# Two SiLU gates computed whole by ScalarE, an expert sum as a chain, and a reordered beginning of each image

**Profile.** How to read it: one execution, slowest core, us unless ns; L and a number is a source line. 1 busy time by engine, 2 the same in 40 slices (tenths; PEclk the granted TensorE clock), 3 DMA queues, 4 the chain that set the end, 5 groups by cost and what they waited for, 6 DMA issues and landing times.

```text
span 9304.4 us, 203706 instructions
## 1 busy us (share of the span) xinstructions
PE 7641.9 (82%) x58428; PEld 4734.3 (51%) x58428; DVE 8049.0 (87%) x14655; ACT 5104.6 (55%) x12218; POOL 1489.2 (16%) x2378
## 2 busy tenths in 40 slices
PE   5888778887788877888778887788877888778887
PEld 3655345553455534655345553455534655355553
DVE  6999679996799967999679996799967999679996
ACT  5666246652566525665256652566525665256652
POOL 1111111111111121111211112111121110211102
PEclk9999899998899989999899998899988999899998
DMA  1000000000000000000000000000000000000000
GB/s 36 2 2 9 22 15 2 2 9 23 14 2 2 9 24 14 2 2 9 24 14 2 2 9 25 13 2 2 10 25 12 2 2 12 23 12 2 2 13 23
DMA packets 153927, 101.29 MB, mean 11 GB/s; under 512 B 102529, under 2 KB 137097, under 8 KB 150793
## 3 DMA queue, kind: packets, MB, share of 16 engines
q1 hardware_dynamic: 153096, 93.07, 3.4%
HBM read 67.40 MB, written 25.62 MB: 10 GB/s over the span
## 4 chain that ended last, share of the span: by engine, by line
DVE 49%; issue 27%; PE 17%; DVEq 4%; ACT 2%; POOL 0%; ACTq 0%; SPq 0%; DMA 0%; POOLq 0%
DVE arena L1204 12%; DVE mix L1276 5%; DVE wide L1245 4%; DVE arena L1215 4%; DVE xd L1263 3%; DVE wide L1243 3%; DVE zg L1299 3%; PE px L745 3%; DVE state L1282 2%; PE pd L830 2%; DVE gm L1260 2%; DVE arena L1339 2%; PE px L503 1%; DVE mix L1516 1%; DVE mix L1166 1%
## 5 line engine op out<-in xcount | busy, mean ns | idle before, releaser
L1204 DVE SCALAR_TENSOR_TENSOR arena<-pre,conv_w,arena 128x256 f32<-128x256 f32 x4752 | 2160.9, 509 | 37.2 <-ACT arena L917 32.9
L439 POOL TENSOR_TENSOR arena<-state,dec 128x128 f32<-128x128 f32 x1024 | 508.8, 505 | 5762.1 <-DVE state L1282 5285.7
L982 ACT ACTIVATE ebuf<-pd 128x1024 f32<-128x1024 f32 x1032 | 1054.6, 1022 | 496.0 <-DVE mix L1276 496.0
L1276 DVE SCALAR_TENSOR_TENSOR mix<-ebuf,gm 128x1024 f32<-128x1024 f32 x1024 | 1247.6, 1218 | 0.0
L536 PE MATMUL px<-ust,w_in 128*128 128x256 f32 x3216 | 886.6, 387 | 0.0
L662 PE MATMUL pyy<-mix,xd 128*32 128x128 f32 x16384 | 660.7, 279 | 227.4 <-DVE mix L1276 227.3
L581 PE MATMUL pd<-shared,cum 128*128 128x512 bf16 x2064 | 621.0, 383 | 155.1 <-DMA shared<-cum_dram 155.1
L1263 DVE TENSOR_TENSOR xd<-pt,wd 128x512 f32<-128x512 f32 x1024 | 697.3, 681 | 0.0
L536 PEld LDWEIGHTS px<-ust,w_in 128*128 128x128 f32 x3216 | 620.8, 194 | 87.4 <-issue 0.4
L662 PEld LDWEIGHTS pyy<-mix,xd 128*32 128x32 f32 x16384 | 385.7, 109 | 520.4 <-DVE mix L1276 361.9
L977 ACT ACTIVATE btok<-pt 128x64 f32<-128x64 f32 x1032 | 219.5, 213 | 738.1 <-PE pt L593 738.0
(11 more groups left out here) (255 smaller groups left out, 15464.9 us busy)
## 6 DMA issues: line engine op xcount, KB each, us to landing
arena<-in_x SPq DMA_DIRECT2D x9, 2048.0 KB, 9.1
shared<-cum_dram SPq DMA_DIRECT2D x1032, 6.0 KB
zg<-in_x SPq DMA_DIRECT2D x64, 256.0 KB, 2.9
out<-br SPq DMA_DIRECT2D x128, 128.0 KB, 1.7
shared<-pairs_dram SPq DMA_DIRECT2D x8, 1024.0 KB, 5.2
power_dram<-power SPq DMA_DIRECT2D x512, 1.0 KB
cum_dram<-cum SPq DMA_DIRECT2D x24, 192.0 KB, 2.1
shared<-local_dram SPq DMA_DIRECT2D x8, 576.0 KB, 3.4
```

What stands on the lines that cost most here:

```text
L982: af(ebuf[:].rearrange("c h t -> c (h t)"), pd[:], ACT.Exp).then_inc(ebuf_ready, 1)
L1204: ins = v.scalar_tensor_tensor(o, pre[k % 2][:, t, r:r + UT], conv_w[:, i, t, r:r + 1], o, ALU.mult, ALU.add)
L1276: v.scalar_tensor_tensor(mix[j][:], ebuf[:], 1.0, gm[j][:].unsqueeze(1).broadcast_to([P, NH, P]), ALU.min, ALU.mult).then_inc(mix_ready, 1)
```

**Old kernel.**

| what | value |
|---|---|
| time, median of 3 | 9296.41 us (9294.48 to 9303.95) |
| the profiled execution's own time | 9306.26 us |
| its span | 9304.4 us |
| busy share of the span | VectorE 87%, PE 82%, ScalarE 55%, GpSimd 16% |
| mean granted TensorE clock | 0.949 of full speed; 1.00 in the loop of units from 130 to 885 us |
| busy from 2460 to 3210 us (750 us, loop of units of the third image) | DVE 729.57, PE 657.93, ACT 508.83, POOL 116.11 us |
| SiLU's VectorE half for the convolution, L1215 | 520 times, 952 ns |
| SiLU's VectorE half for z, L1299 | one per unit, 0.69 us |
| beginning of the third image | first memset at 2362.44 us, first mix of the loop at 2445.34 us |
| in it: last piece of the running sums (ACT L903) to the first exponential of the loop (ACT L982) | 2430.80 to 2442.18 us |
| expert stage | VectorE starts L1516 on px at 2295.41, 2301.49 and 2307.57 us: two tiles in 6.08 us |

**Computes.**

```python
# one scan (four per image); DIN=256, DS=64, NH=8 heads of HD=32, 4 conv taps
zxbcdt = u @ Wi
z, xBC, dt = ...                       # 256, 384 and 8 columns
xBC = jax.nn.silu(causal_conv(xBC, cw))          # first gate
xh, Bm, Cm = ...                       # 256, 64, 64 columns of xBC
dt = jax.nn.softplus(dt + dtb)
dA = jnp.exp(dt * -jnp.exp(Alog))
h  = dA * h + (dt * x) B^T ;  y = h C            # scan over tokens
y  = (y + Dp * xh) * jax.nn.silu(z)              # second gate
y  = y * lax.rsqrt(mean(y * y) + 1e-5) * nw ;  return y @ Wo
# layer 1, experts: E=8, K=2
expert_out = einsum('bnd,edc->bnec', x, expert_w) + expert_b
out = sum over the top 2 of  p_k * expert_out[k]
```

**Change tried.**

- In the loop of units ScalarE computes SiLU whole for z and for the convolution. VectorE's two closing operations are gone, and ScalarE's order is new: both exponentials and the square come first, then the two SiLUs and the copy of C.
- In the expert stage ScalarE scales expert 0 out of PSUM, and VectorE adds the other seven in a chain of 128x128 operations; GpSimd takes no part.
- At the beginning of an image the first two convolutions go ahead of the step sizes, the second half's softplus is cut in two around the first half's running sums, and the splitting goes by pairs of cuts.

```diff
@@ ScalarE, loop of units @@
-                        copy_bc(k + 2, (k + 2) % NBR, b, x + k + 2, v_ + k + 2)
+                        copy_bc(k + 2, (k + 2) % NBR, b, x + k + 2, x + k + 2)
                         copy_tokens(1, n, m + 1, a_ + 2 * k + 1)
                         decay_exp(m + 1, a_ + 2 * k + 1)
-                        copy_c(k + 1, v_ + k + 1)
+                        if k > 0 or not head:
+                            square(k - 1, n - 1)
+                        copy_tokens(0, n + 1, m + 2, a_ + 2 * k + 2)
+                        decay_exp(m + 2, a_ + 2 * k + 2)
                         act.wait_ge(z_mm, HEAD + n + 1)
                         act.wait_ge(y4_ready, HEAD + n - 1)
-                        af(zg[k % 2][:].rearrange("c j d -> c (j d)"), pz[:], ACT.Tanh, scale=0.5).then_inc(tz_ready, 1)
-                        copy_tokens(0, n + 1, m + 2, a_ + 2 * k + 2)
-                        decay_exp(m + 2, a_ + 2 * k + 2)
-                        copy_x(k + 3, (k + 3) % NBR, xl_ + k + 3, x + k + 3, v_ + k + 3,
-                               (k - 1, n - 1) if k > 0 or not head else None)
-                        conv_tanh(k + 2, x + k + 2, v_ + k + 2)
+                        af(zg[k % 2][:].rearrange("c j d -> c (j d)"), pz[:], ACT.Silu).then_inc(zg_ready, 1)
+                        copy_x(k + 3, (k + 3) % NBR, xl_ + k + 3, x + k + 3, x + k + 3)
+                        conv_silu(k + 2, x + k + 2, n + 2)
+                        copy_c(k + 2, x + k + 2)
@@ new, in place of conv_tanh @@
+            def conv_silu(k, xn, n):
+                act.wait_ge(acc_ready, HEAD + xn + 1)
+                act.wait_ge(y_mm, HEAD + 2 * n - 2)
+                act.wait_ge(ct_ready, HEAD + xn - 1)
+                af(xbc[k % 2].rearrange("c t n -> c (t n)"), acc[k % 2].rearrange("c t n -> c (t n)"), ACT.Silu,
+                   scale=2.0).then_inc(xbc_ready, 1)
@@ VectorE, loop of units @@
                         mix_pairs(0, m, a_ + 2 * k)
-                        silu(k + 1, b, v_ + k + 1, m, n)
-
                         for t in range(XT):
                             convolve(k + 2, (k + 2) % NBR, b, x + k + 2, 1, t)
                         scale_tokens(k, 1, m + 1, a_ + 2 * k + 1)
                         mix_pairs(1, m + 1, a_ + 2 * k + 1)
                         update_state(i, 0, m)
-                        dve.wait_ge(tz_ready, HEAD + n + 1)
-                        v.scalar_tensor_tensor(zg[k % 2][:].rearrange("c j d -> c (j d)"),
-                                               zg[k % 2][:].rearrange("c j d -> c (j d)"), 1.0, pz[:],
-                                               ALU.add, ALU.mult).then_inc(zg_ready, 1)
@@ expert stage: VectorE @@
-                def weigh(h, e, s):
...
+                def weigh(h, e):
+                    dve.wait_ge(first_ready, e + 1)
+                    for r in range(1, NE):
+                        if r > 1:
+                            dve.wait_ge(chain_step, e * (NE - 2) + r - 1)
+                        ins = v.scalar_tensor_tensor(expert_sum[h], (px, pd)[h][:, r * P:(r + 1) * P], gate_row[h][:, r:r + 1],
+                                                     expert_sum[h], ALU.mult, ALU.add)
+                        ins.then_inc(chain_step if r < NE - 1 else weighed, 1)
@@ expert stage: ScalarE @@
+                def copy_tile(h, e, s):
+                    act.wait_ge(expert_mm, HEAD + e - 1)
...
+                    af(xst[h], brf[1][:, cols], ACT.Copy).then_inc(xst_ready, 1)
+                    act.wait_ge(weighed, HEAD + e - 1)
...
+                    af(gate_row[h], gate, ACT.Copy).then_inc(row_copied, 1)
+
+                def weigh_first(h, e):
+                    act.wait_ge(expert_mm, HEAD + e + 1)
+                    act.wait_ge(comb_mm, HEAD + e - 1)
+                    act.wait_ge(row_copied, e + 1)
+                    af(expert_sum[h], (px, pd)[h][:, 0:P], ACT.Copy, scale=gate_row[h][:, 0:1]).then_inc(first_ready, 1)
@@ beginning of an image: VectorE @@
-                for half in range(2):
-                    step_bias(half, b)
-                softplus(0, b)
-                softplus(1, b)
-                for half in range(2):
-                    scale_factors(half, b)
-                    for cut in (2 * half, 2 * half + 1):
-                        split_sums(cut, b)
                 for r in range(1, TAPS):
                     for t in range(XT):
                         convolve(0, 0, b, b * CONVS, r, t)
-                silu(0, b, b * SILUS, b * (NG * NBR * 2), b * (NG * NBR))
                 for r in range(1, TAPS):
                     for t in range(XT):
                         convolve(1, 1, b, b * CONVS + 1, r, t)
+                step_bias(0, b)
+                softplus(0, b, 0, len(LOG1P))
+                step_bias(1, b)
+                softplus(1, b, 0, len(LOG1P) // 2)
+                scale_factors(0, b)
+                split_sums((0, 1), b)
+                softplus(1, b, len(LOG1P) // 2, len(LOG1P))
+                scale_factors(1, b)
+                split_sums((2, 3), b)
```

More of the change, by code:

```diff
@@ L144, in hybrid_kernel @@
         cum = sb("cum", [P, L + UT], BF16)
+        lower = sb("lower", [P, 1])
         sums = sb("sums", [P, 8])
@@ L172, in hybrid_kernel @@
                .rearrange("c (s e) -> c s e", e=NE) for i in range(4)]
-        half_sum = [y4[i][:].rearrange("c j (e n) -> c (j e) n", n=P) for i in range(2)]
-        quarter_sum = [y.rearrange("c (e n) -> c e n", n=P) for y in (inside[:, 0, :], inside[:, 1, :])]
+        expert_sum = [y4[i][:, 0, 0:P] for i in range(2)]
+        gate_row = [y4[i][:, 1, 0:NE] for i in range(2)]
         C = slice(DS, P)
@@ L234, in hybrid_kernel @@
         skip_made = sem("skip_made")
+        past_cleared, lower_set = sem("past_cleared"), sem("lower_set")
         sums_dve, sums_step = sem("sums_dve"), sem("sums_step")
@@ L239, in hybrid_kernel @@
             ("mean_mm", "var_mm", "kv_mm", "q_mm", "expert_mm", "comb_mm"))
[L241 to L244, removed]
+        dt_exp, bc_copied, ct_ready, btok_ready = (sem(n) for n in
+            ("dt_exp", "bc_copied", "ct_ready", "btok_ready"))
+        gm_ready, ebuf_ready, squared, branch_copied = (sem(n) for n in
+            ("gm_ready", "ebuf_ready", "squared", "branch_copied"))
         proj_copied, squares_ready, rstd_ready, k_ready, q_ready, xst_ready = (sem(n) for n in
             ("proj_copied", "squares_ready", "rstd_ready", "k_ready", "q_ready", "xst_ready"))
-        ln_ready, half_ready, quarter_ready, x_copied, x_tap0, bc_tap0 = (sem(n) for n in
-            ("ln_ready", "half_ready", "quarter_ready", "x_copied", "x_tap0", "bc_tap0"))
+        ln_ready, first_ready, x_copied, x_tap0, bc_tap0 = (sem(n) for n in
+            ("ln_ready", "first_ready", "x_copied", "x_tap0", "bc_tap0"))
         dtx_ready, lna_ready, cum_ready, acc_ready, xbc_ready, mix_ready = (sem(n) for n in
@@ L384, in _ @@
         def _(pool):
-            head_start(pool, (staged, hd_ready, half_ready))
+            head_start(pool, (staged, hd_ready))
             pool.memset(ones[:], 1.0)
@@ L470, in _ @@
                             pool.wait_ge(local_mm, (b + 1) * LOCAL_PE)
+                            pool.wait_ge(xp_ready, (b + 1) * SLABS + s2)
                         else:
                             pool.wait_ge(row_added, b * SLABS + s2 + 2)
-                        pool.wait_ge(weighed, HEAD + e + h + 1)
-                        pool.wait_ge(quarter_ready, HEAD + e + h - 1)
-                        pool.tensor_tensor(half_sum[h], mix[h][:, 0:4, :], mix[h][:, 4:8, :], ALU.add).then_inc(half_ready, 1)
+                        pool.tensor_tensor(sv[:], epsy[:], epsy[:], ALU.mult).then_inc(image_begun, 1)
                         if h == 0:
@@ L544, in _ @@
                 pe.wait_ge(out_ready, HEAD + b * (L // P))
+                pe.wait_ge(staged, HEAD + (b * (NG + 1) + 1) * NBR)
+                project_x(0, 0, (0, 1), x_mm)
+                project_x(0, 0, (2,), bc_mm)
                 for t in range(NT):
@@ L551, in _ @@
                         turn_steps(t - 1)
+                    if t == 1:
+                        pe.wait_ge(x_copied, HEAD + b * (CONVS + 1) + 1)
+                        project_x(1, 0, (0, 1), x_mm)
+                        pe.wait_ge(bc_copied, HEAD + b * CONVS + 1)
+                        project_x(1, 0, (2,), bc_mm)
                 pe.wait_ge(steps_copied, (b + 1) * NT)
                 turn_steps(NT - 1)
-                pe.wait_ge(staged, HEAD + (b * (NG + 1) + 1) * NBR)
-                project_x(0, 0, (0, 1), x_mm)
-                project_x(0, 0, (2,), bc_mm)
                 for half in range(2):
@@ L609, in _ @@
                 spread_decays(0, 0)
[L610 to L614, removed]
+                turn_and_pair(0, 0, b * CONVS, b * AHEAD, b * (NG * NBR))
                 pe.wait_ge(x_copied, HEAD + b * (CONVS + 1) + 2)
@@ L671, in add_skip @@
                     def add_skip(k, n):
```

(156 more changed lines are left out.)

33 lines of the change are left out of this document (8 added, 25 removed).

**Outcome.** New time over old: 1.1246, so slower.

The changed kernel takes 10454.44 us (median of 4, 10446.23 to 10478.13) beside 9300.18 us for the kernel before (9294.48 to 9304.71): a ratio of 1.1246, 95% interval 1.1225 to 1.1266. It is slower by 12.5%. The profiled execution has a span of 10476.3 us, 1171.9 us over the 9304.4 us of before. The forecast had the sign (9480 us, slower), and the time is far over its range (9240 to 9720 us).

What follows compares the result with a forecast made beforehand. It took a cycle through PE, one table load and z's gate to bound the loop, with VectorE waiting: 9296 + 310 (loop) - 40 (expert stage) - 80 (beginning) = about 9480 us, range 9240 to 9720 us.

Steps and rivals of the forecast that it cites:

- the sign: Whole kernel: the change makes it slower, about 9480 us; chances slower 0.70, faster 0.24, within 0.2% 0.06.
- the price of the loop, +310 us: Loop of units: each unit takes 0.6 us more than now, with VectorE waiting; over 512 units +310 us.
- VectorE sets the loop, and the change takes about 1.5 us a unit from it: Loop of units: VectorE, busy 729.57 of 750 us, sets 11.88 us a unit; alone it would then allow some 10.4 us.
- Two table loads a unit: ScalarE in the loop: SiLU probably does not share the exponentials' table, so each unit pays two loads of 1.28 us.
- The unit takes 12.5 us, by a cycle through PE, one load and z's gate: Loop: 9.35 us from the old trace plus token copy, exponential, one load, SiLU and handing over make 12.5 us.
- The expert stage gives 40 us: Expert stage: a tile falls from 3.04 to about 2.9 us, seven chained operations at about 0.31 us; -40 us over 256 tiles.
- The beginning gives 80 us: Beginning of each image: softplus overlaps the splitting, saving 8 to 12 us an image, -80 us in all.
- The other side: Loop: SiLU and exponential share a table, no loads, unit about 11.1 us, time near 8780 us; chance of faster 0.24.

**Why the forecast had the sign and missed the size.**

The main cause of the 12.5%: each of the 512 units has two loads of ScalarE's function table, 1.28 us each, because SiLU (the x-sigmoid function) is not in the exponentials' table. With the two SiLUs replaced by tanh, all else as changed, the kernel takes 8983 us and not 10454; the loads cost 1471 us. They cost it in two ways. They stand in closed rings of ScalarE and PE (chains of waits from one unit to the next), which they stretch to 12.6 us a unit; and PE's wait in each round, 1.8 us in one piece, brings TensorE's clock down, which makes it 13.7 us. The step of the forecast that failed is the price of the loop, +310 us, summed at full clock throughout: it measured +1085 us.

- *VectorE sets the loop, and the change takes about 1.5 us a unit from it.* Right. It was busy 97% before; without the loads the unit fell from 11.68 to 10.87 us, with VectorE and PE both busy 93%.
- *Two table loads a unit.* Right: 2 x 512 loads of 1283 ns. The Trainium skill, page "ScalarE: Activation LUTs", section "What ACT_TABLE_LOAD costs", gives the same 1283 ns and adds a drain of about 1380 ns, for about 2.66 us a switch. The load agrees, the drain does not show here: before L1040's load ScalarE goes on within 0.03 us, and the next operation starts 0.02 us after it. At full clock two loads cost 12.58 - 10.87 = 1.7 us a unit.
- *The unit takes 12.5 us, by a cycle through PE, one load and z's gate.* The number held at full clock, 12.58 us, and the cycle is there, but another ring is as long. It goes from PE's state update (L653) over the transposes to ScalarE, through its whole order with both loads, to the copy of B's and C's projection (L929) that the state update waits for. With z's gate made by tanh, with no load ahead of it, the full-clock unit stayed at 12.56 us, so this second ring holds it there. In the kernel after the state update waited only 0.15 us for that copy in the units of full clock, so the predicted cycle is about 12.43 us by itself (an estimate, 12.58 less that wait). In the 415 of 448 units in which the clock fell, the state update waited for nothing: there the predicted cycle set the pace, with PE's part of it stretched, and the unit took 13.83 us. I had laid the cycle through the gate because the trace before showed PE's spreading of the decays (L602) behind it, and had not followed the wait of the state update for the copy of B and C. That the ring I had missed is of nearly the same length is luck: had it been longer, 12.5 us would have missed at full clock too.
- *The loop costs +310 us.* This term was mis-sized, and it is the step that failed: it measured +1085 us. My 12.5 us were summed from rows at full clock, and I took for granted that the clock would stay there. With PE standing still 1.8 us in one piece in each unit, the granted clock of the loop fell from 1.00 to 0.87, and the matmuls behind the wait (L627, 1.13 us) took 2.08 us. With idle matmuls of 1.83 us put into that wait the clock was back at 0.98 to 1.00, the unit at 12.6 us and the kernel at 9911 us: 544 us of the loss are the clock. The eight loops took 6553 us there, so the stretched ring without the fallen clock costs another 544 us over the 6009 us of before, and not 310. Some 100 us of this difference come from the unit I read: it took 11.88 us, and the mean unit before takes 11.68 us. The Trainium skill, page "TensorE: Matmul & The Clock Gate", part 1, says that "the default state is throttled, and activity releases the throttle"; the run with idle matmuls agrees. I should have priced a new wait of PE in every unit with a lower clock too: the profile before shows one in the tail, 0.83 from 885 to 1100 us, where PE is busy 74%.
- *The expert stage gives 40 us.* Wrong in sign: a tile went from 3.04 to 3.57 us, +136 us. I took 0.31 us for a chained operation from one that adds two tiles; the chained multiply-add took 0.38 us, 2.67 us for seven, and each chain waits another 0.55 to 0.87 us for ScalarE's gate copy and first scaling, which stand one behind the other. Of the 0.67 us a tile between my 2.9 us and the measured 3.57 us, 0.50 us are the seven operations, and the rest is the handing over, which I had in the sum, but too short.
- *The beginning gives 80 us.* Right: 94 us, from 670.9 to 576.9 us over the eight images.
- *The other side: SiLU and the exponentials share a table, 11.1 us a unit, 8780 us.* They do not. What such a kernel would do was measured by the run with tanh: 10.87 us a unit and 8983 us; with the expert stage 136 us slower, and not faster, the difference to 8780 us is mostly that.

Can ScalarE's 45% of idle time not hide the loads? It can, in the old order. The kernel before with the x-sigmoid function in place of tanh for the convolution has two loads in each unit as well, and takes 9439 us, +1.5%, 11.90 us a unit, with VectorE busy 97%: VectorE's work was the longer ring there. The change took work from VectorE and put square and both exponentials ahead of both gates on ScalarE, and with the loads the rings of ScalarE and PE became the longer ones. No run separates the new order from the work moved off VectorE, so how much each did to this is not shown.

What stays open: why the clock held at 0.98 when PE waited 1.4 and 0.4 us in two pieces, and fell to 0.87 when it waited 1.8 us in one. The numbers are shown, the rule behind them is not. With z's gate made by tanh the kernel took 9950 us, 505 us less than the changed one, through that higher clock and perhaps the spare time that PE then had in the cycle through the gate; the two are not told apart. Of the +181 us in tail and expert stage, some 45 us are not traced to a line.

**What to carry to other kernels.**

Before moving a function to ScalarE, look up whether it shares the table of its neighbours; if not, each unit pays two loads, and they are free only while the ring they stand in is shorter than another engine's work. Follow every wait of the new order, not only the one that shows in the old trace: an engine's idle share does not tell what fits into it. And when a change makes PE wait longer in each round, price the matmuls behind the wait at both levels of the clock, and look at the granted clock first when a loop is slower than its rows sum to.

**What was not expected of the hardware.**

- Matmuls whose result nobody reads made the kernel 5% faster (10454 to 9911 us), by the clock alone.
- The busy share of PE did not order the clock: 86% busy went with 0.87, 83% busy with 0.98, 93% with 1.00.
- Two loads of 1.28 us cost 0.22 us a unit in the kernel before and 1.7 us in the changed one, at the same full clock.
- An fp32 product of 128x128x128 is two matmul instructions in the trace (14 products, 28 instructions, 3.39 us), at about 0.12 us each.
